# Routing moved between expert steps, and x normalised on another engine, in a graph layer with a mixture of experts

**Profiler page.** The page is one execution under the profiler, slowest core; times in us unless marked ns, Lnnn a source line. Parts: engine busy times, 40 slices in busy tenths (PEclk is TensorE's granted clock), DMA queues, the critical chain, the costliest instruction groups (busy, mean ns, idle before and its releaser), DMA issues.

```text
span 2750.7 us, 42198 instructions
## 1 busy us (share of the span) xinstructions
PE 2099.3 (76%) x6300; PEld 1054.3 (38%) x6301; DVE 2096.1 (76%) x5522; ACT 745.5 (27%) x2031; POOL 1826.0 (66%) x1889
## 2 busy tenths in 40 slices
PE   0767777777777777755999999999999995559992
PEld 0533333433444444421222222222222222559991
DVE  7688887776677777668888888888888888856774
ACT  9821111000000000012333333333333334634430
POOL 0057777777777777767777777777777773366254
PEclk9977877778889889877999999999999998569996
DMA  4133333354444444344333333333333335246674
GB/s 116 67 97 101 103 101 103 104 131 139 132 145 145 145 145 144 105 122 127 105 105 105 105 105 104 104 105 105 105 105 105 104 105 181 82 142 212 203 211 138
DMA packets 189290, 337.37 MB, mean 123 GB/s; under 512 B 40149, under 2 KB 129431, under 8 KB 189207
## 3 DMA queue, kind: packets, MB, share of 16 engines
q0 software_dynamic: 89280, 243.91, 30.7%
q1 hardware_dynamic: 99927, 92.55, 10.5%
HBM read 273.02 MB, written 63.30 MB: 122 GB/s over the span
## 4 chain that ended last, share of the span: by engine, by line
POOL 34%; DMA 19%; issue 18%; PE 15%; ACT 3%; ACTq 2%; DVE 2%; POOLq 1%; DVEq 0%
POOL ring L498 33%; DMA ring<-h_rows,stage 9%; DMA ring<-xw_rows,stage 9%; PE ps L1378 4%; PE ps L1489 4%; PE ps L1499 4%; ACTq L645 2%; PE ps L1455 1%; ACT stage L639 1%; PE ps L1477 1%; POOL rows L540 1%; ACT rows L727 1%; PE ps L1445 1%; ACT ring L658 1%; ACTq L639 0%
## 5 line engine op out<-in xcount | busy, mean ns | idle before, releaser
L1378 PE MATMUL ps<-ring,onehot 128*128 x3712 | 1666.8, 565 | 423.1 <-ACTq L660 233.4
L953 DVE TENSOR_TENSOR rows<-rows,ps 128x257 f32 (+1 forms) x1856 | 1029.7, 555 | 457.5 <-PE ps L1378 418.3
L1378 PEld LDWEIGHTS ps<-ring,onehot 128*128 128x128 f32 x3712 | 669.4, 211 | 1408.7 <-issue 1376.9
L498 POOL DMA_INDIRECT ring<-xw_rows,stage x832 | 799.9, 961 | 263.8 <-issue 227.6
L498 POOL DMA_INDIRECT ring<-h_rows,stage x832 | 800.6, 962 | 258.4 <-issue 227.9
L940 DVE TENSOR_SCALAR onehot<-iota_row,erow,nblk 128x128 f32<-128x128 f32 x1888 | 693.3, 370 | 2.4 <-issue 2.0
L658 ACT ACTIVATE ring<-ring 128x256 f32<-128x256 f32 x832 | 346.5, 416 | 672.2 <-DMA ring<-h_rows,stage 672.0
L639 ACT COPY stage<-idx_i 128x8 int32 (+1 forms) x208 | 40.8, 197 | 925.0 <-DMA ring<-xw_rows,stage 491.1
L529 POOL DMA_INDIRECT expert_rows<-rows,idx_i x98 | 105.0, 1071 | 113.4 <-DVEq L1200 84.2
L821 DVE TENSOR_TENSOR big<-big 128x256 f32<-128x256 f32 x448 | 170.1, 421 | 3.8
L540 POOL DMA_INDIRECT rows<-expert_results,idx_i x91 | 89.8, 987 | 115.7 <-DMA expert_results<-ring 75.1
(11 more groups left out here) (164 smaller groups left out, 1127.8 us busy)
## 6 DMA issues: line engine op xcount, KB each, us to landing
expert_rows<-zeros SPq DMA_DIRECT2D x17, 896.0 KB, 4.5
ring<-expert_rows SPq DMA_DIRECT2D x119, 128.0 KB, 2.7
expert_results<-ring SPq DMA_DIRECT2D x119, 128.0 KB, 2.6
ring<-xw_rows,stage POOLq DMA_INDIRECT x832, 2.8
ring<-h_rows,stage POOLq DMA_INDIRECT x832, 2.7
xw_rows<-rows SPq DMA_DIRECT2D x7, 896.0 KB, 4.1
h_rows<-rows SPq DMA_DIRECT2D x7, 896.0 KB, 4.2
rows<-in_x SPq DMA_DIRECT2D x6, 896.0 KB, 11.1
```

Of the source, the lines that this page charges most:

```text
L498: pool.indirect_dma_start(ring[:, (slot + 1) % TURN, 0:D], None, table, bass.IndirectOffsetOnAxis(ap=stage[:, h, c:c + 1], axis=0))\
L953: v.tensor_tensor(row, row, bank[(GROUP * h + c) % ACC_BUFS][:, 0:width], ALU.add).then_inc(added, 1)
L1378: mm(bank[s % ACC_BUFS][:, 0:width], onehot[:, h, c, :], ring[:, ds(chunks[c] % TURN, 1), 0:width].rearrange("p a d -> p (a d)"), start=Tr ...
```

**Old kernel.**

- median of 3 runs: 2753.36 us (2752.91 to 2755.82)
- the profiled execution: its time, its span: 2752.41 us, 2750.7 us
- busy: PE, DVE, ACT, POOL: 2099.3, 2096.1, 745.5, 1826.0 us
- VectorE waits for rstd, for the counts, for the first turned key: 8.3, 8.97, 13.74 us
- first gather issued: 160.04 us
- last add of the second pass: 2307.53 us
- first copy of the expert stage: 2457.08 us
- last matmul of the expert stage: 2696.7 us

**Task.**

```python
x = x + gnn(layernorm(x), edge_index, W_root, W_neigh, b)   # 6250 nodes x 256, 106250 edges
x = x + moe(layernorm(x)[None], router_w, w1, b1, w2, b2)[0]

def gnn(X, edge_index, W_root, W_neigh, b):
    row, col = edge_index
    deg = segment_sum(ones, row); denom = maximum(deg, 1)[:, None]
    neigh_mean = segment_sum(X[col], row) / denom
    H = relu(X @ W_root + neigh_mean @ W_neigh + b)
    gg = segment_sum(abs(H[row] - H[col]) ** 2, row) / denom
    return tanh(gg)

def moe(tokens, ...):                # 8 experts, the best 2 of each token
    probs = softmax(tokens @ router_w.T)
    rw, re = top_k(probs, 2); rw = rw / maximum(rw.sum(-1), 1e-12)
    return tokens + sum over e of combine[:, e] * (gelu(tokens @ w1[e] + b1[e]) @ w2[e] + b2[e])
```

**Patch.** ScalarE no longer takes the statistics of groups 0 and 1 of x: VectorE takes them at two steps of its sort. GpSimd normalises all 49 blocks, a step that ScalarE had. The step of the sort at which VectorE makes rstd moves from 62 to 48, and the turned keys from blocks 38, 42 and 46 to blocks 40 and 46 and behind the last. In the routing stage the scale of a group stands ahead of the places and of the peak of the group before; the shares are taken two groups late, so that the exponentials have two buffers; and the last two shares, the last peak, and the places and chunk tables of parts 1 and 2 stand behind expert steps 0 to 5. The three parts' tables are waited for one by one.

```diff
 TURN_BANK = (4, 5, 4)
-TURN_AT_BLOCK = (38, 42, 46)
+TURN_AT_BLOCK = (40, 46)
 TURN_AT_ENTRIES = (18, 20, 22)
 SORT_PACE = 0.44
-NORM_STEP = 62
+NORM_STEP = 48
+STAT_GROUPS = 2
+STAT_STEPS = (12, 16)
 COUNTS_AT_BLOCK = 26
...
 CLEAR_GAP = 20
+LATE_AT = (0, 1, 2, 4, 5)
+TOTALS_AT = 3
 COMBINE_FROM = (54, 61, 101, 109, 116)
...
-            for g in range(TGRP):
+            def normed(t):
+                if t >= 2:
+                    pool.wait_ge(tr_done, t - 1)
+                pool.sem_inc(pool_turn, 1)
+                pool.tensor_scalar(xn[:, t % 2, :], rows[:, t, 0:D], rstd[:, t:t + 1], nmr[:, t:t + 1],
+                                   ALU.mult, ALU.add).then_inc(xn_done, 1)
+
+            def zero_group(g):
                 pool.wait_ge(xw_stored[g], 16)
...
                     pool.memset(rows[:, g * TBLK:(g + 1) * TBLK, D:2 * D + 1], 0.0).then_inc(rows_zero, 1)
+
+            pool.wait_ge(rstd_ready, 1)
+            for t in range(BLOCKS):
+                normed(t)
+                g, past = divmod(t - 2 * TBLK, TBLK)
+                if g >= 0 and past == TBLK - 1:
+                    zero_group(g)
+            for g in range(TGRP - 2, TGRP):
+                zero_group(g)
             gather_pass(xw_dram, 0)
...
-            act.wait_ge(s_x[0], 16)
-            total(0)
-            for g in range(TGRP):
+            for g in range(STAT_GROUPS, TGRP):
                 act.wait_ge(s_x[g], 32 if g == TGRP - 1 else 16)
-                for t in range(max(g * TBLK, 1), (g + 1) * TBLK):
+                for t in range(g * TBLK, (g + 1) * TBLK):
                     total(t)
-            act.wait_ge(sums_done, BLOCKS)
-            act.mul(nmean[:, :], sums[:, :], -1.0 / D).then_inc(act_step, 1)
+            act.wait_ge(sums_done, BLOCKS - stat)
+            act.mul(nmean[:, stat:BLOCKS], sums[:, stat:BLOCKS], -1.0 / D).then_inc(act_step, 1)
             act.wait_ge(act_step, 1)
-            with act.Fori(0, TGRP) as g:
+            with act.Fori(STAT_GROUPS, TGRP) as g:
                 for j in range(TBLK):
...
                                    bias=nmean[:, ds(t, 1)], accum_out=ssq[:, ds(t, 1)]).then_inc(ssq_done, 1)
-            act.wait_ge(ssq_done, BLOCKS)
+            act.wait_ge(ssq_done, BLOCKS - stat)
+            act.wait_ge(stats_ready, STAT_GROUPS)
             act.wait_ge(consts, 1)
             act.activation(std[:, :], ssq[:, :], ACT.Sqrt, bias=eps_t[:, :], scale=1.0 / D).then_inc(std_done, 1)
-            act.wait_ge(rstd_ready, 1)
-
-
-            def normed(t, par, early=False):
-                if not early:
-                    act.wait_ge(tr_done, t - 1)
-                act.activation(xn[:, par, :], rows[:, ds(t, 1), 0:D].rearrange("p a d -> p (a d)"), ACT.Identity,
-                               bias=nmr[:, ds(t, 1)], scale=rstd[:, ds(t, 1)]).then_inc(xn_done, 1)
...
                 act.wait_ge(lsub_ready, g + 1)
-                act.activation(lg[:, 1, :, :], lg[:, 0, :, :], ACT.Exp).then_inc(ex_ready, 1)
+                act.activation(lg[:, 1 + g % 2, :, :], lg[:, 0, :, :], ACT.Exp).then_inc(ex_ready, 1)
...
                 stds(g)
+                norms(g)
                 if g:
                     exps(g - 1)
-                norms(g)
                 copy_xt(g)
...
             act.wait_ge(twice_ready, 1)
-            act.wait_ge(ct_ready, PARTS)
             for m in range(EXP_CHUNKS):
                 if m % EXP_LOAD == 0:
+                    act.wait_ge(ct_ready, tables_for(m))
                     e = chunk_experts(m)
...
+            def block_stats(g):
+                own = slice(g * TBLK, (g + 1) * TBLK)
+                dve.wait_ge(s_x[g], 16)
+                for t in range(g * TBLK, (g + 1) * TBLK):
+                    last = v.bn_stats(first_bn[:, t, :], rows[:, t, 0:D])
+                last.then_inc(stat_step, 1)
+                dve.wait_ge(stat_step, 2 * g + 1)
+                for t in range(g * TBLK, (g + 1) * TBLK):
+                    last = v.bn_aggr(first_mv[:, t, :], first_bn[:, t, :])
+                last.then_inc(stat_step, 1)
+                dve.wait_ge(stat_step, 2 * g + 2)
+                v.tensor_scalar(ssq[:, own], first_mv[:, own, 1], float(D), None, ALU.mult)
+                v.tensor_scalar(nmean[:, own], first_mv[:, own, 0], -1.0, None, ALU.mult).then_inc(stats_ready, 1)
+
             sort = sorted_list(0)
             for n_step, asked in enumerate(sort):
+                if n_step in STAT_STEPS:
+                    block_stats(STAT_STEPS.index(n_step))
                 if n_step == NORM_STEP:
...
                 norm(g)
+                if g + 2 < TGRP:
+                    products_of(g + 2)
+                scale(g)
                 if counted is not None:
...
                 if g + 2 < TGRP:
-                    products_of(g + 2)
+                    diffs(g + 2)
                 if g:
                     less_peak(g - 1)
-                scale(g)
-                if g + 2 < TGRP:
-                    diffs(g + 2)
-                if g:
-                    shares(g - 1)
-                    counted = part_of_last.get(g - 1)
+                if g >= 2:
+                    shares(g - 2)
+                    counted = part_of_last.get(g - 2)
                     if counted is not None:
...
             v.tensor_scalar(twice[:, :], rstd[:, :], 1.0, None, ALU.add).then_inc(twice_ready, 1)
-            less_peak(TGRP - 1)
-            shares(TGRP - 1)
-            count_picks(PARTS - 1)
-            place_picks(PARTS - 1)
-            chunk_table(PARTS - 1)
+
+            def late_routing(m):
+                if m == LATE_AT[0]:
+                    less_peak(TGRP - 1)
+                    place_picks(PARTS - 2)
+                if m == LATE_AT[1]:
+                    chunk_table(PARTS - 2)
+                    shares(TGRP - 2)
+                if m == LATE_AT[2]:
+                    shares(TGRP - 1)
+                    count_picks(PARTS - 1)
+                if m == LATE_AT[3]:
+                    place_picks(PARTS - 1)
+                if m == LATE_AT[4]:
+                    chunk_table(PARTS - 1)
...
             turn_key(1, 2)
-            with pe.Fori(TURN_AT_BLOCK[1] // 2, TURN_AT_BLOCK[2] // 2) as i:
-                two_blocks(i)
-            turn_key(2, 3)
-            with pe.Fori(TURN_AT_BLOCK[2] // 2, BLOCKS // 2) as i:
+            with pe.Fori(TURN_AT_BLOCK[1] // 2, BLOCKS // 2) as i:
                 two_blocks(i)
             multiply_xn(BLOCKS - 1, 0)
+            turn_key(2, 3)
             pe.wait_ge(xw_made, BLOCKS)
...
                 pe.wait_ge(pcounts_ready, j + 1)
-                mm(bank[0][:, 0:N_EXP], upper[:, :], c8[:, 0, 0:N_EXP], start=True, stop=True)
-                mm(bank[1][:, 0:N_EXP], ones[:, :], c8[:, 0, 0:N_EXP], start=True, stop=True).then_inc(ptotals_done, 1)
+                picks_before, picks_all = pick_sums(j)
+                mm(picks_before, upper[:, :], c8[:, 0, 0:N_EXP], start=True, stop=True)
+                mm(picks_all, ones[:, :], c8[:, 0, 0:N_EXP], start=True, stop=True).then_inc(ptotals_done, 1)
...
                 route(g, g == 0)
-                if g in PART_FROM:
-                    total_picks(PART_FROM.index(g) - 1) if g else None
-            total_picks(PARTS - 1)
+                if g - 1 in PART_FROM[1:]:
+                    total_picks(PART_FROM.index(g - 1) - 1)
...
                     first_layer(m - 1)
+                if m == 2:
+                    pe.wait_ge(lsub_ready, TGRP)
                 if m >= 2:
                     second_layer(m - 2, e[m - 2])
+                if m == TOTALS_AT:
+                    total_picks(PARTS - 1)
```

More of the change, by code:

```diff
@@ L117, in gnn_moe @@
         rw_sb = sb("rw_sb", [P, 2, N_EXP], f32)
+        ps = pb("ps", [P, 8 * 512], f32)
+        bank = [ps[:, 512 * i:512 * (i + 1)] for i in range(8)]
         iota_h = sb("iota_h", [P, P], f16)
@@ L196, in gnn_moe @@
         bn6 = small(TBLK, 6)
+        stat = STAT_GROUPS * TBLK
+        first_bn = oh_flat[:, 0:6 * stat].rearrange("p (j c) -> p j c", j=stat)
+        first_mv = oh_flat[:, 6 * stat:8 * stat].rearrange("p (j c) -> p j c", j=stat)
         mv = sb("mv", [P, TBLK, 2], f32)
-        t7 = sb("t7", [P, 6, TBLK], f32)
-        lg = small(2, TBLK, N_EXP)
+        t7 = sb("t7", [P, 7, TBLK], f32)
+        lg = small(3, TBLK, N_EXP)
         top8 = small(TBLK, 8)
@@ L221, in gnn_moe, with pick_sums, tables_for @@
         pick_pos = small(PICKS)
+        def pick_sums(j):
+            both = bank[(2, 4, 5)[j]]
+            return both[:, 0:N_EXP], both[:, N_EXP:2 * N_EXP]
+        def tables_for(m):
+            return 1 + [j for j in range(PARTS) if min(m + EXP_LOAD, EXP_CHUNKS) > CAP_AT[j]][-1]
         places = idx_i[:, 0:PICKS]
@@ L255, in gnn_moe @@
         rden = sb("rden", [P, BLOCKS], f32)
-        ps = pb("ps", [P, 8 * 512], f32)
-        bank = [ps[:, 512 * i:512 * (i + 1)] for i in range(8)]
         tail_turn = sem("tail_turn")
@@ L266, in gnn_moe @@
```

(28 more changed lines are left out.)

**Predicted.** ScalarE was taken to set the start's pace, and waits for logits to hold up the routing stage. From 2753 us, 8 us at the start and 17 us in routing came off: 2728 us, 2711 to 2746 us in 8 of 10 cases.

**After the run.** Run time went down by 1.2%.

The changed kernel took 2722.28 us (median of 4 runs, 2719.19 to 2724.04) beside 2754.59 us for the kernel before (median of 4 runs, 2752.91 to 2756.60): 32.3 us less, a ratio of 0.9883 with a 95% interval of 0.9868 to 0.9898.

The account below looks back on a forecast made before the run.

Parts of the forecast that it names:

- both places: The change acts before the first gather and between the second pass and the experts; it touches nothing in the passes between.
- the idea that the passes between them hand an earlier start on in full: In the long passes between the two places nothing changes, so a gain or loss at either should reach the end.
- Start, forecast 8 us: Before the first gather: 20 us fewer waits if GpSimd costs VectorE nothing, less a 12 us charge, leaving 8 us.
- the term for GpSimd's effect on the sort: GpSimd's normalisations and the sort's exchanges may hold each other up: half of 49 x 0.5 us, 12 us charged.
- 20 us were counted on net: At the start, most of 31 us of waits go, less 6.3 us of statistics on VectorE and small remainders.
- the three waits: VectorE's sort waits 8.3 us for the deviations, 8.97 us for the counts and 13.74 us for the first turned key.
- Routing, forecast 17 us: Between second pass and experts: first expert flip 34 us earlier, about 17 us given back by late routing, net 17 us.
- the first expert flip 34 us earlier: The first expert flip comes near 2423 us, 34 us earlier, when part 0's sends have landed.
- the forecast's step that with scale first VectorE's own work is the limit: In the routing stage, with scale first, VectorE's own work of some 15 us a group sets the pace.
- The work left for between the expert steps: Late routing, 21.5 us of VectorE between steps 0 and 5, delays chunks needing 1.3 us per 1.98 us: about 17 us back.
- The forecast's reading of the old waits: In the old routing stage each group waited for the logits before its scale: 4.58 us, 0.84 us and so on.
- The forecast's strongest way to slower: A GpSimd step takes 1.6 us and holds the sort; gathers start some 25 us later, giving 2761 us; slower 0.04.

**Why the prediction was right, and where its terms were off.**

The prediction was 2728 us, in a range of 2711 to 2746 us, and 2722.28 us was measured. The direction, both places and the idea that the passes between them hand an earlier start on in full were right. The main cause of the measured 32.3 us: two stretches in which VectorE waited for other engines got shorter, 15.9 us before the first gather and 13.7 us between the second pass and the experts' last matmul. With the change at the start alone the kernel took 15.3 us less, with the change in the routing alone 13.9 us less.

**Start, forecast 8 us, measured 15.9 us: the term for GpSimd's effect on the sort was mis-sized.** Of 31.0 us of waits on ScalarE and TensorE, 29.1 us went (1.63 us before the first turned key are left, and the wait before the last key is 0.3 us longer), the moved statistics cost VectorE 6.4 us (6.3 us forecast), and the sort's exchanges grew by 6.7 us, from 85.3 to 92.0 us. 29.1 - 6.4 - 6.7 is 16.0 us. The prediction charged 12 us for that last term, half of 49 times a guessed 0.5 us. A step of GpSimd took 0.797 us, more than guessed, but it cost the sort only 6.7 / 49 = 0.14 us, or 0.16 us for each of the 42 steps that ran beside an exchange. The rest of the miss, some 3 us, is in the waits: 20 us were counted on net where 22.7 us came (29.1 - 6.4). With the normalisation back on ScalarE the exchanges took 85.3 us again, so the 6.7 us are GpSimd's. In the Trainium skill, the page "SBUF — State Buffer", section "Who interferes with whom", says that a VectorE instruction with two SBUF inputs contends with a GpSimd instruction that reads SBUF, while one with at most one SBUF input outside the two-port modes does not. The trace agrees on where it happens: the seven GpSimd steps with no exchange beside them took 0.55 to 0.57 us, one of them wholly beside the sort's one-input transpose, and the 42 with exchanges beside them 0.56 to 1.09 us.

**That both moves count was right.** The prediction set them together against the three waits. With the statistics alone moved the sort ended 8.3 us earlier, with the normalisation alone 4.0 us, with both 15.9 us (14.5 us in the kernel with the old routing). Each is one profiled execution, and the 4.0 us are not clear of noise in the kernel's time: 2747.09 us beside 2749.80 us, a ratio whose interval, 0.9975 to 1.0004, has 1 in it.

**Routing, forecast 17 us, measured 13.7 us: both terms were too large, and in part cancelled.** The forecast had the first expert flip 34 us earlier; in its stretch it came 28.3 us earlier (120.7 us behind the second pass in place of 149.05 us). The forecast named the 28 transfers of part 0 as what the flip waits for, and they were. But their places came late: with scale ahead VectorE waited 7.2 us for the square root on ScalarE, 6.6 us of them ahead of these places, about what the 5.7 us short of the forecast would take. ScalarE does the next group's tanh first (7 x 0.41 us) and loads a table (1.28 us) before the square root, and in the second group one before the tanh too. So the forecast's step that with scale first VectorE's own work is the limit failed in the second and third groups. The work left for between the expert steps was charged 17 us and gave back 14.6 us.

The forecast's reading of the old waits, that each group waited for the logits, was not exact: 5 of 7 groups did, 15.6 us together and up to 7.1 us at once, and VectorE also waited 8.4 us for the sums of the picks, which the forecast did not name. In the changed kernel 2.7 us and nothing are left of them.

**What the routing gain is made of.** With the last shares and places put ahead of the expert steps again the stretch from the second pass to the experts' last matmul was 381.7 us, against 375.2 us in the changed kernel and 388.9 us before. With the shares taken one group late as well, as before the change, and the places of part 1 back in the loop with them, it was 389.0 us, VectorE waiting 14.3 us for exponentials and 4.8 us for logits. So the forecast's reason, the logits' wait taken out of the loop, is right only with the shares two groups late.

**The forecast's strongest way to slower** wanted a GpSimd step of 1.6 us that holds the sort for most of it. The step took half of that and held the sort for 0.14 us.

**The passes:** the 4.3 us that they are shorter in the profiled pair were in no term, and nothing shows that they should have been: a kernel whose start is unchanged had them 3.0 us shorter too, and seven kernels with parts of the change had them within 2.7 us of each other. The two changes measured apart gained 15.3 and 13.9 us, together 29.2 us of the 32.3 us; their intervals, some 5 us either way, do not tell the remaining 3 us apart from nothing.

**What to carry to other kernels.**

Where an engine waits several times for one chain on another engine, take load off the chain at each of its links in one change: here one link alone gave 4.0 or 8.3 us and both 15.9 us, and a look at the total would have thrown the first away. When a result is needed by nobody soon (the shares), take it as many iterations late as it takes for its producer never to be waited for, and double its buffer; moved by one step less, the wait only changes its name. Work put between the first steps of a pipelined stage is not free while the filling engine has little slack: 14.6 us of 28.3 us were given back, and half of the net gain was in the order of the loop.

**What the runs showed of the hardware.**

GpSimd's normalisation of 128x256 elements took 0.55 us at its shortest and 1.09 us at its longest; the two-input exchange of VectorE beside it, 0.41 us at its shortest, took up to 0.67 us, against at most 0.47 us where ScalarE normalised. From the timeline of GpSimd in the changed kernel, a step beside a transpose and two beside exchanges:

```profile
100.85 0.55 POOL L526 TENSOR_SCALAR hi_room<-rows,rstd,nmr 128x256 f32<-128x256 f32 x1
...
124.81 0.56 POOL L526 TENSOR_SCALAR hi_room<-rows,rstd,nmr 128x256 f32<-128x256 f32 x1 [0.47 <-PE ps L1358]
126.05 1.07 POOL L526 TENSOR_SCALAR hi_room<-rows,rstd,nmr 128x256 f32<-128x256 f32 x1 [0.68 <-PE ps L1358]
```

The Trainium skill's page "SBUF — State Buffer", section "Who interferes with whom", calls the shared ports an exclusive lock and says, of VectorE's two-port modes, that the side that comes second is fully blocked for the other's whole instruction. Had exchanges been blocked like that, by all of a step of 0.55 us, the sort would have lost some 20 us or more over the 42 steps that ran beside exchanges (an estimate); it lost 6.7 us, and no exchange was longer than the shortest one by more than 0.26 us, so here the measurement decides: in this kernel the cost was 0.14 us a step for VectorE and 0.797 - 0.55 = 0.25 us for GpSimd.

The clock of the router's matmuls differed from one execution to the next, and the old order of the routing stage was open to it. In the changed kernel's timeline of TensorE the 28 matmuls of a group took

```profile
2312.66 3.29 PE L1499 MATMUL ps<-rw_sb,onehot 128*128 128x8 f32 x28 [0.52 <-ACT onehot L753]
...
2327.32 6.14 PE L1499 MATMUL ps<-rw_sb,onehot 128*128 128x8 f32 x28 [0.52 <-ACT onehot L753]
```

and with the statistics alone moved, where the routing stage is that of before,

```profile
2371.81 3.31 PE L1487 MATMUL ps<-rw_sb,onehot 128*128 128x8 f32 x28 [0.52 <-ACT onehot L754]
...
2386.24 4.02 PE L1487 MATMUL ps<-rw_sb,onehot 128*128 128x8 f32 x28 [0.72 <-ACT onehot L754]
```

The granted clock in the old stage of the kernel before was 0.50 (1.2 GHz) for most of its length and six of seven groups took 6.14 us; its stretch was 388.9 us. With the statistics alone moved, the granted clock was 0.59 in this stage, one group of seven took 6.14 us and the stretch was 379.7 us, with the same code of the stage. Two more kernels with the old stage lie between, with four groups at 6.14 us each: 387.0 us with the start of the change alone, 385.2 us with the normalisation alone moved. In the new order the stretch did not follow the level: it was 375.2 us in the changed kernel, with five of seven groups at 6.14 us, and 374.1 us with the routing changed alone, with all seven, and VectorE waited 2.7 us for logits in both. The 13.7 us are therefore a comparison at mostly the lower level; beside the quickest old stage seen the gain would be 4.4 to 5.5 us. That the level is what moved the old stage is argued from these four executions, not forced by a run. Part of what the new order brings is that VectorE hardly waits for these matmuls, whatever their clock.
